# The combine phase of a graph layer: chunks of five row tiles, and row tiles one by one

## The chip, the cores and the metric

One core of a Trainium2 chip runs the kernel. The metric is the device time of one execution in microseconds (us). Lower is better. TensorE (PE) multiplies and transposes, VectorE (DVE), ScalarE (ACT) and GpSimd (POOL) work on rows, and SyncE (SP) issues most of the DMAs.

## The reference

A layer over 3125 nodes of 256 features: a graph attention, a linear attention over all nodes ("mix"), a residual, and a mixture of eight experts. What is computed around the change is the end of the first three and the choice of experts:

```python
xn = _layernorm(x)
# graph attention: agg (sums over edges of w*V), deg, V
msgs = jnp.where(deg[:, None, None] > 0, agg, V)
out = msgs.reshape(N, H * D) @ Wo + bo
y = out + xn
y = (y - mean(y)) / jnp.sqrt(var(y) + 1e-05) * gamma + beta
# linear attention: q, k, v in 8 heads of 32, context = k^T v
D_inv = 1.0 / jnp.maximum(jnp.einsum('bhnd,bhd->bhn', q, k_sum), 1e-06)
attn = jnp.einsum('bhnd,bhde->bhne', q, context) * D_inv[..., None]
mix = attn.reshape(N, C) @ Wproj.T + bproj
x = x + y + mix
xf = _layernorm(x)
logits = xf @ gate_w + gate_b
probs = jax.nn.softmax(logits, axis=-1)
top2_vals, top2_idx = jax.lax.top_k(probs, 2)
# out = x + sum over the two chosen experts of weight * FFN(xf)
```

## The kernel before

The program is a row of blocks, each with an instruction list written by hand for each engine, and with semaphores between engines: projection, edges, **combine**, routing, experts, and a final sum. Between blocks all engines meet. Only the combine block (`phase_combine`, L942 to L1257) is touched. The 3125 rows lie in 25 tiles (NT) of 128 rows, and the 25 tiles in 5 chunks (NC_) of CT_ = 5.

For one tile i the work is a chain over the engines:

- TensorE `mix(i)` multiplies q with the block-diagonal context into ps_a (L1205); VectorE `scale_mix(i)` takes the reciprocal of the sums (L1056) and writes the scaled tile AT (L1057).
- VectorE `messages(c)` divides the aggregated values by their sums for a chunk (L1048), after GpSimd's `empty_nodes(c)` has put in the values of nodes without edges (L1005, L1007; chunk 0 is done by VectorE, L1044 and L1045).
- TensorE `turn(i)` transposes message and AT (L1213, L1215), ScalarE copies the result to mT (L1152), TensorE `product(i)` multiplies with Wo and WP (L1223, eight weight loads).
- VectorE `head(i)` adds both products to Y (which holds the normed rows and a bias) and X (L1064, L1065) and takes the row statistics of Y (L1068).
- First norm, by chunks: `variance(c)` (L1077, L1080), the root on ScalarE (L1165), `inverse_deviation(c)` (L1087 to L1089), then ScalarE norms each row tile (L1168), GpSimd multiplies with gamma (`scale`, L1012), VectorE `residual(c)` adds Y to X for five tiles (L1095) and takes the statistics of X (L1098).
- Second norm, by chunks, in the same way with L1171, which overwrites Y; SyncE stores Y by chunks (L992).
- TensorE `gate_turn(j)` transposes the normed tile (L1230), ScalarE copies it (L1157), and `gate(j)` multiplies with the gate's weights (L1236), with a lag of GL = 15 tiles behind the loop.

At the end VectorE makes the softmax and picks the two largest of eight for all rows (L1126 to L1144). The order on each engine is that of its loop: on TensorE the loop at L1245, on VectorE the one at L1103, on ScalarE the one at L1173, and on GpSimd the one at L1016. An instruction whose semaphore is not there holds back all that stands behind it on its engine.

Of the kernel before, what the change touches and what calls it, by code (L numbers as in the profile page):

```python
# [941 lines left out]
def phase_combine(nc, sem, T, d):  # L942
# [4 lines left out]
    s_am, s_t, s_tc, s_pr, s_q, s_sq, s_a, s_rc, s_yn, s_yg, s_xf, s_xt, s_gt, s_gc, s_gp, s_res = (sem("cb_" + n) for n in  # L947
        ("mix_products", "turned", "turned_copied", "products", "added", "variance", "deviation", "inverse_deviation", "normed",
         "scaled", "second_normed", "rows_stored", "gate_turned", "gate_copied", "gate_products", "residuals"))
# [4 lines left out]
    X, rstd, nmr, QT, ACC, Y, VB = (T[n] for n in ("X", "rstd", "nmr", "QT", "ACC", "Y", "VB"))  # L954
# [16 lines left out]
    with nc.Block() as block:  # L971
# [24 lines left out]
        def _(pool):  # L996
# [19 lines left out]
            for c in range(NC_):  # L1016
                scale(c)
                if c + 3 < NC_:
                    empty_nodes(c + 3)

        @block.vector
        def _(v):
# [694 lines left out]
```

## Time and profile before

| what | us |
|---|---|
| median of 3 runs (lowest, highest) | 1329.26 (1327.82, 1331.74) |
| the profiled execution, its own time | 1328.79 |
| its span, first to last instruction | 1327.0 |
| busy: TensorE matmuls, its weight loads | 1111.3, 862.3 |
| busy: VectorE, ScalarE, GpSimd | 929.8, 812.6, 770.5 |

The span holds all blocks. The combine block begins at about 853.5 us of the span and ends at about 1017. A row of the timeline gives the start, the duration, the engine, the line, the operation with its output and inputs, and in brackets how long the engine stood idle before it and on what. Instructions of one engine overlap a little, so the distance between two starts says what an instruction costs its engine, and the duration says when its result is there.

### The profile page before, as it was taken

How to read it: one execution, taken by the hardware profiler on the slowest of the kernel's cores; microseconds unless marked ns; L12 is line 12 of the kernel's file. 1: busy time of each engine (PE TensorE's matmuls, PEld its weight loads, DVE VectorE, ACT ScalarE, POOL GpSimd, SP SyncE). 2: the span in 40 equal slices, each digit the busy share in tenths (PEclk: the TensorE clock that was granted, in tenths of full speed). 3: DMA queues.
4: the chain of work that ended last, by engine and by line, in shares of the span. 5: the costliest groups of instructions: out<-in, count | busy, mean ns of one | idle time of the engine just before them, and what ended most of it. 6: DMA issues, size and time to landing. Idle time of an engine off the chain costs nothing. (4 is left out here: it accounts for less than half of the span.)

```text
span 1327.0 us, 26813 instructions
## 1 busy us (share of the span) xinstructions
PE 1111.3 (84%) x7285; PEld 862.3 (65%) x7286; DVE 929.8 (70%) x2039; ACT 812.6 (61%) x2868; POOL 770.5 (58%) x853
## 2 busy tenths in 40 slices
PE   5999957999999999999999998476763699999950
PEld 3777734766666676767676666365652399999940
DVE  6677449999999999999999997446654612122116
ACT  3345401988888888888888888412451166766730
POOL 4766667777777777777777772035120744555520
PEclk9999976999999999999999999989975799999985
DMA  7332378888888888888888882290113612222218
GB/s 227 113 114 104 131 206 247 236 234 240 233 234 233 236 233 233 238 235 236 231 237 232 236 232 72 81 337 1 41 41 105 213 61 67 67 67 70 66 39 285
DMA packets 132431, 223.67 MB, mean 169 GB/s; under 512 B 25015, under 2 KB 88702, under 8 KB 132314
## 3 DMA queue, kind: packets, MB, share of 16 engines
q0 software_dynamic: 43456, 138.49, 35.9%
q1 hardware_dynamic: 88858, 83.76, 20.5%
q8 instruction: 57, 0.93, 0.3%
q14 instruction: 60, 0.49, 0.1%
HBM read 191.20 MB, written 30.97 MB: 167 GB/s over the span
## 5 line engine op out<-in xcount | busy, mean ns | idle before, releaser
L611 POOL DMA_INDIRECT KV<-kv,ixs x464 | 487.0, 1050 | 144.0 <-issue 140.1
L627 ACT ACTIVATE KV<-KV,WS 128x65 f32<-128x65 f32 x1792 | 453.5, 337 | 20.6 <-ACT RR L653 16.9
L719 PE MATMUL ps_o<-KV,PM 128*128 128x260 f32 x928 | 256.0, 398 | 24.2 <-DVE PM L817 12.1
L700 PE MATMUL ps_qe<-Q,PT 128*128 x1392 | 198.3, 281 | 8.6 <-DVE KV L806 7.8
L719 PEld LDWEIGHTS ps_o<-KV,PM 128*128 128x128 f32 x928 | 158.4, 190 | 68.1 <-issue 28.0
L700 PEld LDWEIGHTS ps_qe<-Q,PT 128*128 128x128 bf16 x1392 | 138.1, 100 | 57.6 <-issue 11.4
L725 PE MATMUL ps_o<-ACC,ident 128*128 x464 | 153.8, 413 | 0.0
L806 DVE TENSOR_TENSOR KV<-KV,ps_qe 128x512 f32<-128x512 f32 x232 | 148.5, 668 | 0.2
L799 DVE TENSOR_TENSOR KV<-KV,ps_u 128x1024 f32<-128x1024 f32 x116 | 139.6, 1204 | 8.8 <-DMA KV<-kv,ixs 8.7
L1536 DVE TENSOR_TENSOR YG<-ps_y,B 128x256 f32<-128x256 f32 x56 | 23.8, 425 | 168.3 <-PE ps_y L1510 168.3
L812 DVE TENSOR_REDUCE S<-KV 128x16 f32<-128x1024 f32 x116 | 139.4, 1202 | 2.0
L1453 ACT ACTIVATE HT<-ps_h,WB 128x128 f32<-128x128 f32 x224 | 82.4, 368 | 60.4 <-PE ps_h L1494 47.6
L635 ACT COPY ACC<-ps_o 128x260 f32 x232 | 84.5, 364 | 55.2 <-PE ps_o L725 52.0
L1494 PE MATMUL ps_h<-XT,WB 128*128 128x128 f32 x896 | 115.4, 283 | 0.0
L1424 POOL DMA_INDIRECT ytab<-YG,DX x56 | 55.4, 990 | 92.8 <-issue 83.1
L1494 PEld LDWEIGHTS ps_h<-XT,WB 128*128 128x128 f32 x896 | 105.9, 194 | 5.2 <-issue 2.2
L1510 PE MATMUL ps_y<-W,HT 128*128 x448 | 105.8, 379 | 0.0
L725 PEld LDWEIGHTS ps_o<-ACC,ident 128*128 128x128 f32 x464 | 76.7, 189 | 21.5 <-issue 9.7
L690 PE MATMUL ps_u<-rel,OT 64*128 64x64 bf16 x1392 | 61.1, 192 | 30.8 <-DVE OT L789 24.6
L1510 PEld LDWEIGHTS ps_y<-W,HT 128*128 128x128 f32 x448 | 80.9, 190 | 8.7
L690 PEld LDWEIGHTS ps_u<-rel,OT 64*128 64x128 bf16 x1392 | 49.9, 96 | 54.7 <-DVE OT L789 36.9
L817 DVE TENSOR_TENSOR PM<-iota_f,DC 128x512 f32<-128x512 f32 x116 | 78.3, 675 | 3.7 <-PE ps_o L719 3.7
(304 smaller groups left out, 1665.7 us busy)
## 6 DMA issues: line engine op xcount, KB each, us to landing
dlb<-dl_rows SPq DMA_DIRECT2D x116, 128.0 KB
W<-in_f_W_dram SPq DMA_DIRECT2D x16, 512.0 KB, 6.6
tyb<-ty_rows SPq DMA_DIRECT2D x116, 64.0 KB
KV<-kv,ixs POOLq DMA_INDIRECT x464
kv<-kvb SPq DMA_DIRECT2D x25, 258.0 KB, 2.5
xs_rows<-xs SPq DMA_DIRECT2D x25, 256.0 KB, 2.6
YF<-ytab SPq DMA_DIRECT2D x8, 640.0 KB, 9.1
VB<-kv SPq DMA_DIRECT2D x5, 650.0 KB, 8.3
```

The costliest lines, as they stand in the source:

```text
L611: pool.indirect_dma_start(kv[:, c % KR, n, :], None, d["kv"], bass.IndirectOffsetOnAxis(ap=T["ixs"][:, c % KR, n:n + 1], axis=0)).then_inc ...
L627: m = a.activation(part, part, ACT.Copy, scale=W[:, c % 2, s * H + h:s * H + h + 1])
L635: a.copy(ACC[:, bass.ds(at, A)], T["ps_o"][:, p % 2, 0:A]).then_inc(s_acc, 1)
L690: m = pe.matmul(T["ps_u"][:, h, k * D:(k + 1) * D], T["OT"][half, G_ // 2 % 2, k * P:(k + 1) * P], T["rel3"][half, n, :], start=(n == 0), ...
L700: m = pe.matmul(T["ps_qe"][:, p % 3, k, :], T["PT"][:, h, (p % 2 * 2 + k) * P:(p % 2 * 2 + k + 1) * P], T["Q3"][:, bass.ds(at + n * C, C)] ...
L719: m = pe.matmul(T["ps_o"][:, p % 2, 0:A], PM[:, p // 2 % 2, p % 2 * 2 + k, :], kv[:, c % KR, 2 * x + k, C:KVW], start=(k == 0), stop=False)
L725: pe.matmul(T["ps_o"][:, p % 2, 0:A], T["ident"][:, :], ACC[:, bass.ds(at, A)], start=False, stop=True).then_inc(s_o, 1)
L799: v.tensor_tensor(k, k, T["ps_u"][:, G_ % 2, 0:G * D].rearrange("p (s d) -> p s d", s=G).unsqueeze(2).broadcast_to([P, G, H, D]), ALU.add) ...
L806: v.tensor_tensor(k, k, T["ps_qe"][:, p % 3, :, :], ALU.mult).then_inc(s_mu, 1)
L812: v.tensor_reduce(S[:, c % 2, g * G * H:(g + 1) * G * H].rearrange("p (s h) -> p s h", h=H), keys(G_).rearrange("p s (h d) -> p s h d", h= ...
L1494: r = pe.matmul(T["ps_h"][:, m, 0:SLOTS], WB[:, u % 2, k * HID + m * P:k * HID + (m + 1) * P], XT[:, u % 2, k, :], start=(k == 0), stop=(k ...
L1510: r = pe.matmul(T["ps_y2"][:, (u % YB) * HB + w, 0:C], HT[:, u % 2, m, w * P:(w + 1) * P], T["W2"][:, bass.ds(at + m * C, C)], start=(m == ...
```

## The change

All norms of the combine block run by single tiles. The lags are numbers: in iteration i of each engine's loop, TensorE makes mix i+3, the gate's turn i-7, turn i+1, product i and gate i-7 (GL is 7 now). VectorE makes the message and AT of tile i+2, the first norm's inverse of tile i-2 (INV) and the second's of tile i-6 (INV2), and the head of tile i; the second statistics are those of tile i-4 (ST2) and are aggregated at i-5 (AG2). The addition of 1e-05 ahead of the root moves from VectorE into ScalarE's root, as its bias. The two instructions that made the offset are one. GpSimd adds Y to X for each tile right behind the scaling with gamma; before, VectorE did this for five tiles. Statistics and deviations of the two norms get tiles of their own.

```diff
     CT_ = 5
     NC_ = NT // CT_
-    GL = 3 * CT_
+    INV, ST2, AG2, INV2, GL = 2, 4, 5, 6, 7
...
-            def scale(c):
-                for i in tiles(c):
-                    pool.wait_ge(s_yn, i + 1)
-                    pool.tensor_tensor(Y[:, i, :], Y[:, i, :], T["gamma"][:, :], ALU.mult).then_inc(s_yg, 1)
+            def scale(t):
+                pool.wait_ge(s_yn, t + 1)
+                pool.tensor_tensor(Y[:, t, :], Y[:, t, :], T["gamma"][:, :], ALU.mult).then_inc(s_yg, 1)
+
+            def residual(t):
+                pool.wait_ge(s_yg, t + 1)
+                pool.wait_ge(s_q, t + 1)
+                pool.tensor_tensor(X[:, t, :], X[:, t, :], Y[:, t, :], ALU.add).then_inc(s_res, 1)
             empty_nodes(1)
             empty_nodes(2)
             pool.wait_ge(s_gw, 48)
-            for c in range(NC_):
-                scale(c)
-                if c + 3 < NC_:
-                    empty_nodes(c + 3)
+            for t in range(NT):
+                scale(t)
+                residual(t)
+                if t % CT_ == CT_ - 1 and t // CT_ + 3 < NC_:
+                    empty_nodes(t // CT_ + 3)
...
-            def messages(c):
-                vb, m = chunk(VB, c), chunk(acc3, c)
-                if c == 0:
-                    v.wait_ge(s_vt[c], 16)
-                    q(v.tensor_tensor(by_head(vb), by_head(vb), spread(iz, c, D + 1), ALU.mult))
-                    q(v.tensor_tensor(m, m, vb, ALU.add))
-                else:
-                    v.wait_ge(s_pv, 2 * c)
-                v.tensor_tensor(vb[:, :, 0:C].rearrange("p t (h d) -> p t h d", h=H), by_head(m)[:, :, :, 0:D], spread(dn, c, D),
-                                ALU.mult).then_inc(s_ms, 1)
...
+            def message(t):
+                wait(v, s_pv, 2 * (t // CT_))
+                v.tensor_tensor(VB[:, t, 0:C].rearrange("p (h d) -> p h d", h=H), acc3[:, t, :].rearrange("p (h d) -> p h d", h=H)[:, :, 0:D],
+                                dn[:, t, :].unsqueeze(2).broadcast_to([P, H, D]), ALU.mult).then_inc(s_ms, 1)
+
+            def mix_sums(i):
+
+                v.wait_ge(s_am, i + 1)
+                note(v.reciprocal(T["rd"][:, i % 2, :].rearrange("p (a h) -> p a h", a=2),
+                                  ps_a[:, i % 2, 0:264].rearrange("p (x h) -> p x h", h=4)[:, ::65, :]), "rd", i)
...
-            def residual(c):
-
-                v.wait_ge(s_yg, (c + 1) * CT_)
-                v.wait_ge(s_q, (c + 1) * CT_)
-                v.tensor_tensor(chunk(X, c), chunk(X, c), chunk(Y, c), ALU.add).then_inc(s_res, 1)
-                v.wait_ge(s_res, c + 1)
-                for t in tiles(c):
-                    v.bn_stats(T["stats2"][:, t, :], X[:, t, :]).then_inc(s_v, 1)
-                q.n += CT_
-
-            messages(0)
-            scale_mix(0)
-            for c in range(NC_ + 2):
-                for k in range(CT_):
-                    i = c * CT_ + k
-                    if i + 1 < NT:
-                        scale_mix(i + 1)
-                    if k == 0 and 1 <= c <= NC_:
-                        variance(c - 1)
-                    if k == 1 and 1 <= c <= NC_:
-                        inverse_deviation(c - 1)
-                    if k == 1 and c >= 2:
-                        residual(c - 2)
-                    if k == 2 and c >= 2:
-                        variance(c - 2)
-                    if k == 2 and c + 1 < NC_:
-                        messages(c + 1)
-                    if k == 3 and c >= 2:
-                        inverse_deviation(c - 2)
-                    if i < NT:
-                        head(i)
+            def row_statistics(t, rows, norm):
+                note(v.bn_stats(T["stats2"][:, norm, t % 2, :], rows[:, t, :]), "stats", norm, t)
+
+            def variance(t, norm, signal):
+                noted("stats", norm, t)
+                v.bn_aggr(T["mv2"][:, norm, t, :], T["stats2"][:, norm, t % 2, :]).then_inc(signal, 1)
+
+            def inverse(t, norm, deviation):
+                v.wait_ge(deviation, t + 1)
+                note(v.reciprocal(T["rs2"][:, norm, t:t + 1], T["rs2"][:, norm, t:t + 1]), "rs", norm, t)
+
+            def offset(t, norm, signal):
+                noted("rs", norm, t)
+                v.scalar_tensor_tensor(out=T["nm2"][:, norm, t:t + 1], in0=T["mv2"][:, norm, t, 0:1], scalar=-1.0, in1=T["rs2"][:, norm, t:t + 1],
+                                       op0=ALU.mult, op1=ALU.mult).then_inc(signal, 1)
...
+            first_messages()
+            for t in range(2):
+                message(t)
+                mix_sums(t)
+                scale_mix(t)
+            for i in range(NT + INV2 + 1):
+                if i + 2 < NT:
+                    mix_sums(i + 2)
+                if 0 <= i - INV < NT:
+                    inverse(i - INV, 0, s_a1)
+                if 0 <= i - INV2 < NT:
+                    inverse(i - INV2, 1, s_a2)
+                if i + 2 < NT:
+                    message(i + 2)
+                    scale_mix(i + 2)
+                if 0 <= i - INV < NT:
+                    offset(i - INV, 0, s_rc1)
+                if 0 <= i - INV2 < NT:
+                    offset(i - INV2, 1, s_rc2)
+                if 0 <= i - 1 < NT:
+                    variance(i - 1, 0, s_sq1)
+                if 0 <= i - AG2 < NT:
+                    variance(i - AG2, 1, s_sq2)
+                if i < NT:
+                    head(i)
+                if 0 <= i - ST2 < NT:
+                    v.wait_ge(s_res, i - ST2 + 1)
+                    row_statistics(i - ST2, X, 1)
+                if i < NT:
+                    noted("y", i)
+                    row_statistics(i, Y, 0)
...
-            for c in range(NC_ + 3):
-                for k in range(CT_):
-                    i = c * CT_ + k
-                    if i < NT:
-                        turned(i)
-                    if 1 <= c <= NC_:
-                        if k == 0:
-                            deviation(c - 1)
-                        if k == 1:
-                            a.wait_ge(s_rc, len(norms))
-                        if 1 <= k <= 3:
-                            for t in ((0, 1), (2, 3), (4,))[k - 1]:
-                                scale_row((c - 1) * CT_ + t)
-                    if 2 <= c < NC_ + 2:
-                        if k == 2:
-                            deviation(c - 2)
-                        if k == 3:
-                            a.wait_ge(s_rc, len(norms))
-                        if k >= 3:
-                            for t in ((0, 1), (2, 3, 4))[k - 3]:
-                                second_norm((c - 2) * CT_ + t)
-                    if i >= GL:
-                        gate_turned(i - GL)
...
+            def deviation(t, norm, variance, signal):
+                a.wait_ge(variance, t + 1)
+                a.activation(T["rs2"][:, norm, t:t + 1], T["mv2"][:, norm, t, 1:2], ACT.Sqrt, bias=T["eps"][:, 0:1]).then_inc(signal, 1)
...
+            turned(0)
+            for i in range(NT + GL + 1):
+                if 0 <= i - GL < NT:
+                    gate_turned(i - GL)
+                if i + 1 < NT:
+                    turned(i + 1)
+                if 0 <= i - INV < NT:
+                    scale_row(i - INV)
+                if 0 <= i - INV2 < NT:
+                    second_norm(i - INV2)
+                if 0 <= i - 1 < NT:
+                    deviation(i - 1, 0, s_sq1, s_a1)
+                if 0 <= i - AG2 < NT:
+                    deviation(i - AG2, 1, s_sq2, s_a2)
...
             def turn(i):
-                pe.wait_ge(s_ms, i // CT_ + 1)
+                pe.wait_ge(s_ms, i + 1)
                 pe.wait_ge(s_as, i + 1)
                 wait(pe, s_tc, i - 1)
                 for k in range(2):
@@ -1240,20 +1242,21 @@
             mix(0)
             mix(1)
             turn(0)
+            mix(2)
             pe.wait_ge(s_wo, 16)
             pe.wait_ge(s_wp, 16)
-            for i in range(NT + GL):
-                if i + 2 < NT:
-                    mix(i + 2)
+            for i in range(NT + GL + 1):
+                if i + 3 < NT:
+                    mix(i + 3)
+                if 0 <= i - GL < NT:
+                    gate_turn(i - GL)
                 if i + 1 < NT:
                     turn(i + 1)
-                if i >= GL:
-                    gate_turn(i - GL)
                 if i < NT:
                     product(i)
                 if i == GL:
                     pe.wait_ge(s_gw, 48)
-                if i >= GL:
+                if 0 <= i - GL < NT:
                     gate(i - GL)
```

The order of instructions, at three places. On **VectorE**, around a tile in the middle of the loop (ps_a is the mix, AT the scaled mix, VB the messages, Y and X the rows, mv and rstd the statistics). Before:

```order
L1064 TENSOR_TENSOR Y<-Y,ps_y 128x256
L1065 TENSOR_TENSOR X<-X,ps_y 128x256
L1068 BN_STATS stats<-Y 128x6
L1056 RECIPROCAL rd<-ps_a 128x8
L1057 SCALAR_TENSOR_TENSOR AT<-rd,ps_a 128x256
L1087 RECIPROCAL rstd<-rstd 128x5
L1088 TENSOR_TENSOR nmr<-mv,rstd 128x5
L1089 TENSOR_SCALAR nmr<-nmr 128x5
L1095 TENSOR_TENSOR X<-X,Y 128x1280
L1098 BN_STATS stats<-X 128x6 x5
L1064 TENSOR_TENSOR Y<-Y,ps_y 128x256
```

And of the change (rs and nm are the inverse deviations and offsets):

```order
L1071 RECIPROCAL rd<-ps_a 128x8
L1097 RECIPROCAL rs<-rs 128x1 x2
L1065 TENSOR_TENSOR VB<-ACC,dn 128x256
L1078 SCALAR_TENSOR_TENSOR AT<-rd,ps_a 128x256
L1101 SCALAR_TENSOR_TENSOR nm<-mv,rs 128x1 x2
L1093 BN_AGGR mv<-stats 128x2 x2
L1085 TENSOR_TENSOR Y<-Y,ps_y 128x256
L1086 TENSOR_TENSOR X<-X,ps_y 128x256
L1089 BN_STATS stats<-X 128x6
L1089 BN_STATS stats<-Y 128x6
```

Every tile now has the same rows, the message is one of 256 elements in each tile instead of one of 1280 in every fifth, the addition of 1280 elements is gone, and the AT ahead of the head of tile i is that of tile i+2, where it was that of tile i+1 (the rows do not tell the tile; the loops do).

On **TensorE**, one tile with its gate. Before:

```order
L1205 MATMUL ps_a<-MB,QT 128x132 x2
L1213 MATMUL ps_t<-ident,VB 128x128 x2
L1215 MATMUL ps_t<-ident,AT 128x128 x2
L1230 MATMUL ps_g<-ident,Y 128x128 x2
L1223 MATMUL ps_y<-Wo,mT 128x256 x2
L1223 MATMUL ps_y<-WP,mT 128x256 x2
L1236 MATMUL ps_s<-GW,gT 128x8 x2
```

And of the change:

```order
L1207 MATMUL ps_a<-MB,QT 128x132 x2
L1232 MATMUL ps_g<-ident,Y 128x128 x2
L1215 MATMUL ps_t<-ident,VB 128x128 x2
L1217 MATMUL ps_t<-ident,AT 128x128 x2
L1225 MATMUL ps_y<-Wo,mT 128x256 x2
L1225 MATMUL ps_y<-WP,mT 128x256 x2
L1238 MATMUL ps_s<-GW,gT 128x8 x2
```

The gate's turn stands ahead of the turn of message and AT, and the mix is that of tile i+3 instead of i+2. On **GpSimd**, the start of its list. Before:

```order
L1005 TENSOR_TENSOR VB<-VB,iz 128x1300
L1007 TENSOR_TENSOR ACC<-ACC,VB 128x1300
L1005 TENSOR_TENSOR VB<-VB,iz 128x1300
L1007 TENSOR_TENSOR ACC<-ACC,VB 128x1300
L1012 TENSOR_TENSOR Y<-Y,gamma 128x256 x5
L1005 TENSOR_TENSOR VB<-VB,iz 128x1300
L1007 TENSOR_TENSOR ACC<-ACC,VB 128x1300
```

And of the change:

```order
L1012 TENSOR_TENSOR Y<-Y,gamma 128x256
L1017 TENSOR_TENSOR X<-X,Y 128x256
L1012 TENSOR_TENSOR Y<-Y,gamma 128x256
L1017 TENSOR_TENSOR X<-X,Y 128x256
L1006 TENSOR_TENSOR VB<-VB,iz 128x1300
L1008 TENSOR_TENSOR ACC<-ACC,VB 128x1300
```

The pairs of 1300 elements stay four, two at the start and one each behind tiles 4 and 9; each scaling has an addition behind it.

## Rows read from the trace of the kernel before

**Rows 1.** Busy time by stage: stretch, its length, busy time (instructions) of each engine, clock, DMA.
```profile
853.50:869.30 15.80, 5.86 (x30) 5.44 (x31) 8.74 (x18) 1.17 (x2) 2.52 (x4) 0.68 0.96 322
869.30:975.90 106.60, 75.29 (x431) 65.83 (x431) 63.91 (x204) 35.94 (x76) 35.95 (x28) 0.97 0.29 96
975.90:1008.30 32.40, 22.53 (x93) 16.74 (x92) 11.10 (x43) 14.42 (x34) 4.06 (x5) 0.55 0.17 58
1008.30:1017.00 8.70, 0.00 (x0) 0.00 (x0) 7.04 (x20) 0.53 (x2) 0.10 (x1) 0.50 0.00 0
```
**Rows 2.** One line's instructions: the head's first addition; durations, first and last start.
```profile
L1064 DVE TENSOR_TENSOR Y<-Y,ps_y x25: 402/421/423, 869.3 to 975.9; 128x256 f32<-128x256 f32 x25
```
**Rows 3.** VectorE's waits in the combine block: for whom, total, times, longest.
```profile
DVE Y L1064 <- PE ps_y L1223: 44.2, 20, 4.2
DVE LG L1126 <- PE ps_s L1236: 16.4, 1, 16.4
```
**Rows 4.** Timeline, one tile with its gate, 948.2 to 952.6 us.
```profile
948.21 0.20 PEld L1213 LDWEIGHTS ps_t<-ident,VB 128*128 128x128 f32 x2 [1.06 <-issue]
...
948.59 0.25 PEld L1230 LDWEIGHTS ps_g<-ident,Y 128*128 128x128 f32 x2
...
948.81 0.73 PEld L1223 LDWEIGHTS ps_y<-Wo,mT 128*128 128x128 f32 x4
...
950.43 0.63 PEld L1236 LDWEIGHTS ps_s<-GW,gT 128*128 128x128 f32 x4
...
950.85 0.42 DVE L1064 TENSOR_TENSOR Y<-Y,ps_y 128x256 f32<-128x256 f32 x1 [2.21 <-PE ps_y L1223]
950.98 0.53 PEld L1205 LDWEIGHTS ps_a<-MB,QT 128*128 128x128 f32 x4
951.01 0.70 PE L1205 MATMUL ps_a<-MB,QT 128*128 128x132 f32 x4
951.19 0.41 DVE L1065 TENSOR_TENSOR X<-X,ps_y 128x256 f32<-128x256 f32 x1
...
951.85 0.19 DVE L1056 RECIPROCAL rd<-ps_a 128x8 f32<-128x8 f32 x1
...
952.08 0.42 DVE L1057 SCALAR_TENSOR_TENSOR AT<-rd,ps_a 128x256 f32<-128x256 f32 x1
952.57 0.20 PEld L1213 LDWEIGHTS ps_t<-ident,VB 128*128 128x128 f32 x2 [1.06 <-issue]
```
**Rows 5.** Timeline, the last two gates.
```profile
1005.21 1.02 PE L1236 MATMUL ps_s<-GW,gT 128*128 128x8 f32 x4 [0.46 <-ACT gT L1157]
...
1007.22 1.02 PE L1236 MATMUL ps_s<-GW,gT 128*128 128x8 f32 x4 [0.46 <-ACT gT L1157]
```
**Rows 6.** Timeline, two places where VectorE and GpSimd meet.
```profile
874.93 2.37 POOL L1005 TENSOR_TENSOR VB<-VB,iz 128x1300 f32<-128x1300 f32 x1 [2.25 <-DMA VB<-kv]
875.04 3.60 DVE L1048 TENSOR_TENSOR VB<-ACC,dn 128x1280 f32<-128x1280 f32 x1
...
925.32 2.94 POOL L1007 TENSOR_TENSOR ACC<-ACC,VB 128x1300 f32<-128x1300 f32 x1
...
925.86 2.41 DVE L1088 TENSOR_TENSOR nmr<-mv,rstd 128x5 f32<-128x5 f32 x1
```
**Rows 7.** Single lines: durations (shortest/median/longest), first and last start.
```profile
L1088 DVE TENSOR_TENSOR nmr<-mv,rstd x10: 164/166/2414, 894.4 to 991.5; 128x5 f32<-128x5 f32 x10
...
L1095 DVE TENSOR_TENSOR X<-X,Y x5: 1491/1493/1493, 915.5 to 984.4; 128x1280 f32<-128x1280 f32 x5
...
L1012 POOL TENSOR_TENSOR Y<-Y,gamma x25: 717/725/1278, 895.6 to 983.7; 128x256 f32<-128x256 f32 x25
```
**Rows 8.** ScalarE's norm and root in the combine block, grouped by line.
```profile
L1168 ACT ACTIVATE Y<-Y,nmr,rstd 128x256 f32<-128x256 f32 x25 | 14.0, 597 | 13.2 <-DVE nmr L1089 13.2
L1165 ACT ACTIVATE rstd<-rstd 128x5 f32<-128x5 f32 x10 | 2.1, 208 | 23.4 <-DVE rstd L1080 23.4
```
**Rows 9.** The store of the normed rows (L992), from issue to landing.
```profile
DMA to landing us min/median/max: 3.3/3.3/3.3
```

More of the change, by code:

```diff
@@ L946, in phase_combine @@
          "empty_nodes", "empty_added", "messages", "mix_scaled"))
[L947 to L949 removed]
+    s_am, s_t, s_tc, s_pr, s_q, s_sq1, s_a1, s_rc1, s_yn, s_yg, s_res, s_sq2, s_a2, s_rc2, s_xf, s_xt, s_gt, s_gc, s_gp, s_e = (sem("cb_" + n) for n in
+        ("mix_products", "turned", "turned_copied", "products", "residual_added", "variance", "deviation", "inverse_deviation", "normed",
+         "scaled", "residuals", "second_variance", "second_deviation", "second_inverse_deviation", "second_normed", "rows_stored",
+         "gate_turned", "gate_copied", "gate_products", "gate_exponents"))
     CT_ = 5
     NC_ = NT // CT_
[L952 removed]
+    INV, ST2, AG2, INV2, GL = 2, 4, 5, 6, 7
     s_vt, s_xr = ([sem(f"cb_{n}{c}") for c in range(NC_)] for n in ("v_rows", "q_and_residual_rows"))
[L954 removed]
+    X, QT, ACC, Y, VB = (T[n] for n in ("X", "QT", "ACC", "Y", "VB"))
     ps_a, ps_t2, ps_y, ps_g, mT, gT, AT, MB = (T[n] for n in ("ps_a2", "ps_t2", "ps_y", "ps_g", "mT", "gT", "AT", "MB"))
@@ new lines, in _, with note, noted, first_messages @@
+            at = {}
+            def note(ins, *key):
+                ins.then_inc(s_v, 1)
+                q.n += 1
+                at[key] = q.n
+            def noted(*key):
+                v.wait_ge(s_v, at[key])
+            def first_messages():
+                vb, m = chunk(VB, 0), chunk(acc3, 0)
+                v.wait_ge(s_vt[0], 16)
+                q(v.tensor_tensor(by_head(vb), by_head(vb), spread(iz, 0, D + 1), ALU.mult))
+                q(v.tensor_tensor(m, m, vb, ALU.add))
+            def message(t):
+                wait(v, s_pv, 2 * (t // CT_))
+                v.tensor_tensor(VB[:, t, 0:C].rearrange("p (h d) -> p h d", h=H), acc3[:, t, :].rearrange("p (h d) -> p h d", h=H)[:, :, 0:D],
+                                dn[:, t, :].unsqueeze(2).broadcast_to([P, H, D]), ALU.mult).then_inc(s_ms, 1)
@@ L1069, in head @@
-                q.n += 1
-            norms = []
-            def variance(c):
-                v.wait_ge(s_v, q.n)
-                for t in tiles(c):
-                    v.bn_aggr(T["mv2"][:, t, :], T["stats2"][:, t, :]).then_inc(s_v, 1)
-                q.n += CT_
-                v.wait_ge(s_v, q.n)
-                v.tensor_scalar(rstd[:, c * CT_:(c + 1) * CT_], T["mv2"][:, c * CT_:(c + 1) * CT_, 1], EPS, None, ALU.add).then_inc(s_sq, 1)
-            def inverse_deviation(c):
-                t0, t1 = c * CT_, (c + 1) * CT_
-                norms.append(c)
-                v.wait_ge(s_a, len(norms))
-                q(v.reciprocal(rstd[:, t0:t1], rstd[:, t0:t1]))
-                q(v.tensor_tensor(nmr[:, t0:t1], T["mv2"][:, t0:t1, 0], rstd[:, t0:t1], ALU.mult))
-                v.tensor_scalar(nmr[:, t0:t1], nmr[:, t0:t1], -1.0, None, ALU.mult).then_inc(s_rc, 1)
@@ L1128, in _ @@
             q(v.tensor_reduce(mx[:, :], LG[:, :, :], AX.X, ALU.max))
-            v.tensor_tensor(LG[:, :, :], LG[:, :, :], b3(mx), ALU.subtract).then_inc(s_sq, 1)
-            v.wait_ge(s_a, len(norms) + 1)
+            v.tensor_tensor(LG[:, :, :], LG[:, :, :], b3(mx), ALU.subtract).then_inc(s_e, 1)
+            v.wait_ge(s_e, 2)
             q(v.tensor_reduce(mx[:, :], LG[:, :, :], AX.X, ALU.add))
@@ L1199, in _ @@
+            a.wait_ge(s_e, 1)
+            a.activation(T["LG"][:, :, :], T["LG"][:, :, :], ACT.Exp).then_inc(s_e, 1)
         @block.tensor
```

38 lines of the change are left out of this document (13 added, 25 removed).

## Prediction

> **What bounds the kernel now.** I began with the busy time of each engine by stage. The combine phase has four stretches [rows 1]: 15.8 us of loading, 106.6 us from the first to the last tile's product, 32.4 us after the last product, and 8.7 us of softmax and top-2, which VectorE does alone. TensorE works 75.3 us of the 106.6 at a granted clock of 0.97, and 22.5 us of the 32.4 at 0.55. The 25 heads run from 869.3 to 975.9 [rows 2], so the 24 intervals between them take 4.44 us each. The wait list says where VectorE loses time: 44.2 us on the products of L1223 and 16.4 us on the last gate [rows 3].
>
> The timeline of one tile shows why [rows 4]. The head of a tile starts at 950.85, VectorE adds, adds, takes statistics and only then, at 952.08, scales the next mix tile (AT). TensorE, whose next turn needs that AT, stands until 952.57. Then come turn, gate turn and product again, and the next head. This is a closed ring: head, AT, turn, product, head. Its period is the start of one turn to the next, 952.57 - 948.21 = 4.36 us, in which TensorE loads weights for only part of the time. Nothing in the ring is saturated.
>
> After the last head, the trace shows the other loss: 15 gates are still to do, because the gate runs 15 tiles behind. They follow one another at 1007.22 - 1005.21 = 2.01 us [rows 5], at a granted clock that is mostly the lower level (1.2 GHz): TensorE turns, ScalarE copies, TensorE multiplies. The last ends at 1007.22 + 1.02 = 1008.24, and VectorE's softmax begins at 1008.3.
>
> **The change, part by part.** (1) *The ring is cut.* In the new order VectorE makes the AT of tile i+2 ahead of the head of tile i, and TensorE's mix runs one tile further ahead. Turn i+2 no longer waits for head i. What is late next is TensorE itself. Its cost per tile from the starts of its weight loads in [rows 4]: turn 948.59 - 948.21 = 0.38, gate turn 0.22, product 950.43 - 948.81 = 1.62, gate 950.98 - 950.43 = 0.55, and mix between 0.53 (its loads) and 0.70 (its matmuls), for which I take 0.62, the middle, since loads and matmuls overlap. That is 3.39 us with a gate and 2.62 without. The gate now runs seven tiles behind, so 7 of the 24 intervals are without and 17 with a gate: 7 x 2.62 + 17 x 3.39 = 18.3 + 57.6 = 75.9 us.
>
> (2) *VectorE must fit beneath it.* Per tile it issues six instructions of 256 elements (message, AT, two adds, two statistics), one every 951.19 - 950.85 = 0.34 us: 2.04 us. The reciprocal of the mix sums costs 0.23 (952.08 - 951.85). Six one-column instructions (two inverses, two offsets, two aggregations) cost between nothing and 0.17 each (the median of L1088, [rows 7]): together 2.3 to 3.3, below 3.39. The small instructions grow in number, since each was issued for five tiles at once; TensorE's work hides them, and without that cover they would cost up to 1.0 us per tile, 25 us.
>
> (3) *GpSimd adds the residual.* One scaling of 256 elements takes 0.73 [rows 7], so scaling and residual take some 1.5 us of a 3.39 us tile. VectorE sheds the 1280-element add of 1.49 us per five tiles [rows 7]. GpSimd is on no path here while it keeps up: besides the two it has four pairs of 1300-element instructions in the phase, 2.37 and 2.94 us each [rows 6], or 21 us, so that its sum is 25 x 1.5 + 21 = 59 us in some 100.
>
> (4) *The price of (3) is a lock.* Rows show that a VectorE instruction with two operands in SBUF and a GpSimd instruction do not run together. The message of 1280 elements began at 875.04 just after a GpSimd instruction and took 3.60 [rows 6], where an add of the same size takes 1.49 [rows 7]; the five-element multiply of L1088 began at 925.86 in a GpSimd add and took 2.41 [rows 6] against a median of 0.17 [rows 7]. In the new order each tile has a message and two offsets that read two SBUF tensors. I expect the short GpSimd instructions to do little harm: they start when ScalarE has normed a row, about 0.6 us after the offset [rows 8], and by the next message VectorE has the head and two statistics to do, none of which has two SBUF operands. The four long pairs are different. Two of them lie on the first tiles, as before, and two come after tiles 4 and 9. Each pair can hold VectorE for nothing (if it has slack) up to 2.37 + 2.94 = 5.3 us. I take 2.9, one long instruction waited out, which is between the two single blocks seen (2.1 and 2.2 us) and the whole pair: 4 x 2.9 = 11.6 us, with 0 and 21 as ends.
>
> The Trainium skill, SBUF — State Buffer, section "Who interferes with whom", says that a VectorE instruction with two SBUF inputs and a GpSimd instruction that reads SBUF exclude each other for the whole of an instruction, whichever starts first; by this the offsets, a form of instruction that no row has with both inputs in SBUF, would be held as the multiply of L1088 was. By that rule the sum stands as it is; if only the messages were held, half of the 11.6 us would go and the time would be some 6 us lower.
>
> (5) *The start.* TensorE runs one more mix (about 0.7 us) ahead of the first product, so the first head comes at about 870.0. ScalarE was busy 35.9 + 14.4 us in the two stretches [rows 1]; 50 roots of 0.21 [rows 8] in place of 10 make it 59 us, or 2.3 per tile, below TensorE's.
>
> (6) *The end.* After the last head, seven gates are left instead of fifteen, each behind a second norm that goes round through VectorE and ScalarE. A round there is root 0.21, inverse 0.17, offset 0.17, with both norms 1.2, and hops: about 1.9 us, and 1.4 once only the second norm is left [rows 7, 8]. If TensorE falls to 1.2 GHz again, the gates' own 2.01 us counts. I take 7 x 2.01 + 0.4 for the drain = 14.5 us; ends 12 and 18. The last store of rows lands 3.3 us after its issue [rows 9] and lies under the 8.6 us of softmax.
>
> **The sum.** 870.0 + 75.9 + 11.6 + 14.5 = 972.0 for the start of the softmax, against 1008.3: 36.3 us less. The profiled execution took 1328.79 us, which leaves 1292.5. The median of the three runs is 1329.26, 0.5 higher, so my forecast for the median is **1293.0 us**. Routing, experts and the final sum are untouched and only begin earlier.
>
> **The rivals.**
> *Locks hidden.* TensorE is a tile ahead, and VectorE's blocks vanish in its slack; the end is the latency chain of 12 us. Then 870.0 + 75.9 + 12 = 957.9, or 50.4 less: 1279. For it speaks that VectorE has up to 1 us of slack per tile; against it that the blocks seen in the trace were passed straight on to the next head. I give 0.13.
>
> *VectorE becomes the bound.* If every message meets one short GpSimd instruction, and the small instructions cost their full 0.17, VectorE needs 3.3 + 0.73 = 4.0 us per tile: 870.0 + 24 x 4.0 + 11.6 + 14.5 = 992.1, 16.2 less: 1313. The longer instructions of GpSimd for the residual speak for it; that they start only after the offset speaks against. 0.12, most of it for something milder, near 1305.
>
> *Slower: the lock in turns.* GpSimd and VectorE could fall into step, so that message and both offsets each wait out one 0.73 us instruction, and the end runs in the same step. VectorE then needs 3.3 + 3 x 0.73 = 5.5 us per tile: 870.0 + 24 x 5.5 + 14.5 = 1016.5 even with nothing for the long pairs, 8.2 more: 1337. The point from which this decides is a tile time of (1008.3 - 870.0 - 14.5) / 24 = 5.2 us with the long pairs inside. GpSimd has only two short instructions per tile, so three waits per tile need a queue of work behind it; that it was busy only 36.0 of the 106.6 us [rows 1] speaks against. 0.04. The same page and section of the Trainium skill would allow it, since it lets either engine block the other in full.
>
> *The change does nothing to the ring.* If a wait I took for satisfied (turn on the message, or the statistics on GpSimd's residual) closes a new ring of the old length, only the shorter end is left: 870.0 + 106.6 + 14.5 = 991.1, 17.2 less: 1312. The lag of four tiles between head and second statistics makes that unlikely. 0.06; no change within 0.3%, 0.02.
>
> **How the numbers follow.** The forecast has 0.63, with 1283 to 1302 as its own bounds: the long pairs at 1.5 to 20 us, or the tail at 12 to 18, not both at an end together. The rivals add a part on each side, and the range from 1283 to 1309 leaves out about 2 in 10: half of the hidden locks (0.07), what of the bound VectorE lies above 1309 (0.03), the old ring (0.06), and the two cases near and above the old time (0.06). About 0.3%, 4 us, is what a measurement of this kernel can tell from no change. Faster by more 0.94; within it 0.02; slower 0.04.
>
> **What would show it.** Right: heads about 3.4 us apart from tile 7 on with TensorE's weight loads nearly gapless; VectorE waiting on products only shortly; two longer intervals where GpSimd's 1300-element instructions run; seven gates after the last head, and the softmax starting near 972. Wrong: messages or offsets of 0.7 us and more on most tiles (the lock), TensorE still waiting on AT at each turn (the ring), or a tail over 18 us.

## The result, and the profile after

The changed kernel took 1291.31 us in the median of eight runs (1290.44 to 1292.47), the kernel before 1328.54 beside it (1327.43 to 1331.74). The ratio is 0.9717 with a 95% interval of 0.9706 to 0.9727: 37.2 us less, where 36.3 were forecast. The profiled execution took 1294.14 us, 2.8 above that median; its span is 1292.4.

Busy time by stage, to lay beside [rows 1], with the same columns:

```profile
853.50:871.40 17.90, 7.21 (x34) 6.11 (x32) 10.83 (x24) 1.54 (x3) 3.50 (x5) 0.71 0.92 305
871.40:958.40 87.00, 78.60 (x475) 70.85 (x475) 71.96 (x286) 51.69 (x126) 50.73 (x51) 0.94 0.36 120
958.40:973.80 15.40, 10.98 (x45) 7.96 (x45) 6.36 (x31) 9.96 (x25) 4.34 (x6) 0.58 0.25 83
973.80:982.40 8.60, 0.00 (x0) 0.00 (x0) 7.03 (x20) 0.52 (x2) 0.01 (x1) 0.50 0.02 7
```

The stretch from the first to the last head fell from 106.6 to 87.0 us, the end from 32.4 to 15.4. TensorE now works 90% of the loop. The softmax takes what it took.

VectorE's waits, to lay beside [rows 3]:

```profile
DVE Y L1085 <- PE ps_y L1225: 15.1, 17, 3.0
...
DVE LG L1139 <- PE ps_s L1238: 4.1, 1, 4.1
```

44.2 us of waiting on products became 15.1, and the wait for the last gate 4.1 for 16.4.

Where nothing disturbs it, TensorE's weight loads for one tile follow one another like this (timeline):

```profile
930.36 0.53 PEld L1207 LDWEIGHTS ps_a<-MB,QT 128*128 128x128 f32 x4
930.81 0.25 PEld L1232 LDWEIGHTS ps_g<-ident,Y 128*128 128x128 f32 x2
931.03 0.25 PEld L1215 LDWEIGHTS ps_t<-ident,VB 128*128 128x128 f32 x2
931.25 0.25 PEld L1217 LDWEIGHTS ps_t<-ident,AT 128*128 128x128 f32 x2
931.47 0.73 PEld L1225 LDWEIGHTS ps_y<-Wo,mT 128*128 128x128 f32 x4
...
933.09 0.63 PEld L1238 LDWEIGHTS ps_s<-GW,gT 128*128 128x128 f32 x4
933.64 0.53 PEld L1207 LDWEIGHTS ps_a<-MB,QT 128*128 128x128 f32 x4
```

No row has idle time in brackets. From mix to mix it is 933.64 - 930.36 = 3.28 us, and eight intervals in a row, from the head at 923.67 to that at 949.91, have this length. TensorE is the bound there, as the forecast said; in [rows 4] the same engine stood before each turn.

The loop also has bad places. This is the one behind tile 9, where GpSimd's last long pair runs:

```profile
912.11 2.37 POOL L1006 TENSOR_TENSOR VB<-VB,iz 128x1300 f32<-128x1300 f32 x1
...
912.38 2.38 DVE L1065 TENSOR_TENSOR VB<-ACC,dn 128x256 f32<-128x256 f32 x1
...
914.55 2.99 POOL L1008 TENSOR_TENSOR ACC<-ACC,VB 128x1300 f32<-128x1300 f32 x1
914.68 0.41 DVE L1078 SCALAR_TENSOR_TENSOR AT<-rd,ps_a 128x256 f32<-128x256 f32 x1
915.01 2.62 DVE L1101 SCALAR_TENSOR_TENSOR nm<-mv,rs 128x1 f32<-128x1 f32 x2
...
917.71 0.38 DVE L1085 TENSOR_TENSOR Y<-Y,ps_y 128x256 f32<-128x256 f32 x1
...
918.74 0.69 PE L1232 MATMUL ps_g<-ident,Y 128*128 128x128 f32 x2 [2.81 <-ACT Y L1182]
...
919.86 1.40 PEld L1225 LDWEIGHTS ps_y<-Wo,mT 128*128 128x128 f32 x4
...
921.35 1.62 PEld L1225 LDWEIGHTS ps_y<-WP,mT 128*128 128x128 f32 x4
```

The message, 0.41 us by itself, starts 0.27 us into GpSimd's multiply and ends 0.28 us behind it. The two offsets behind it wait out the add. The head, ready since about 914, starts at 917.71. The second norm on ScalarE stands behind the offset, so TensorE stands 2.81 us at the gate's turn. After that the product's loads take 1.40 + 1.62 us instead of 0.73 + 0.84: the stretch from 896.7 to 923.7 has a granted clock of 0.87, the one from 923.7 to 958.4 has 1.00. The heads of this place are 6.86 and 5.96 us apart.

The clock fell once more, early in the loop, where a message held by the second pair made AT late and with it the mix that waits for this AT (the interval of 4.44 us between the heads of 882.16 and 886.60):

```profile
882.02 0.80 PE L1207 MATMUL ps_a<-MB,QT 128*128 128x132 f32 x4 [2.00 <-DVE AT L1078]
...
883.26 1.40 PEld L1225 LDWEIGHTS ps_y<-Wo,mT 128*128 128x128 f32 x4
...
884.75 1.41 PEld L1225 LDWEIGHTS ps_y<-WP,mT 128*128 128x128 f32 x4
```

The whole set of messages and offsets of the changed kernel (shortest, median, longest):

```profile
L1065 DVE TENSOR_TENSOR VB<-ACC,dn x25: 399/407/2379, 862.0 to 951.4; 128x256 f32<-128x256 f32 x25
...
L1101 DVE SCALAR_TENSOR_TENSOR nm<-mv,rs x50: 145/153/2546, 876.2 to 969.5; 128x1 f32<-128x1 f32 x50
```

Most meet nobody. The few that meet a long GpSimd instruction carry the price.

### The profile page after: what moved, and what is told of

It is laid out like the page before. It is cut to its first block and busy times, and to the rows that moved or that the text cites. A ratio compares the mean times of both kernels' runs of the same rounds, so it can differ in the third digit from the quotient of the medians.

```text
span 1292.4 us, 26974 instructions
## 1 busy us (share of the span) xinstructions
PE 1105.7 (86%) x7285; PEld 859.4 (66%) x7286; DVE 936.8 (72%) x2115; ACT 823.6 (64%) x2908; POOL 786.1 (61%) x878
```

## The experiments

Twelve kernels ran, each beside the kernel before on one chip. Ratios are to the kernel before, so that kernels of different jobs can be compared; the changed kernel has 0.9717.

| kernel | ratio (95% interval) | median us |
|---|---|---|
| e1: gate lag 15 | 0.9802 (0.9785 to 0.9820) | 1300.83 |
| e2: AT behind the head | 1.0077 (1.0057 to 1.0097) | 1337.83 |
| e3: kernel before, ring cut alone | 0.9807 (0.9789 to 0.9825) | 1301.17 |
| e4: without the two late pairs | 0.9674 (0.9657 to 0.9692) | 1283.88 |
| e5: residual on VectorE | 0.9768 (0.9752 to 0.9785) | 1298.67 |
| e6: mix two ahead | 0.9715 (0.9699 to 0.9732) | 1291.68 |
| e7: pairs in pieces | 0.9650 (0.9634 to 0.9667) | 1282.00 |
| e8: lags one shorter | 0.9740 (0.9720 to 0.9760) | 1294.73 |
| e9: pieces, lags shorter | 0.9654 (0.9640 to 0.9667) | 1280.58 |
| e10: pieces, gate behind | 0.9640 (0.9626 to 0.9653) | 1278.71 |
| e11: pieces, both | 0.9652 (0.9639 to 0.9665) | 1280.36 |
| e12: pieces, turn early | 0.9704 (0.9690 to 0.9717) | 1286.07 |

**e1, the lag alone undone.**

```diff
-    INV, ST2, AG2, INV2, GL = 2, 4, 5, 6, 7
+    INV, ST2, AG2, INV2, GL = 2, 4, 5, 6, 15
```

> The gate runs 15 tiles behind again, all else as in the changed kernel. Theory (the end costs what is left of gates, 2.01 us each): 15 gates after the last head instead of 7, 8 x 2.01 = 16 us more, and 8 intervals of the loop without a gate, 0.5 to 0.75 us less each: 10 to 12 us slower than the changed kernel, 1301 to 1303. Rival (the end is the chain of norms, the gates follow in its shadow): within 3 us of 1291.

0.9802, so 0.0085 x 1328.5 = 11.3 us of the gain hang on the lag. The loop became shorter (80.5 us, since fewer gates lie in it) and the end longer (30.7). The tail's term holds.

**e2, the ring closed again, by the order on VectorE.** The mix stays three ahead.

```diff
                     message(i + 2)
-                    scale_mix(i + 2)
...
                     row_statistics(i, Y, 0)
+                if i + 2 < NT:
+                    scale_mix(i + 2)
```

> VectorE makes the AT of tile i+2 at the end of iteration i, behind the head, instead of ahead of it; all else as in the changed kernel. Theory (the old loop was a ring head, AT, turn, product): the ring is back, 4 x 0.34 + 0.46 + 0.44 + 1.62 + 0.4 = 4.3 us per tile against 3.28 in the steady stretch, about 1 us on most of 24 tiles: 1308 to 1314. Rival (the loop got shorter because VectorE lost the long instructions): within 4 us of 1291.

1.0077: slower than the kernel before, far from what I expected. The timeline of one tile:

```profile
952.45 0.42 DVE L1085 TENSOR_TENSOR Y<-Y,ps_y 128x256 f32<-128x256 f32 x1 [4.11 <-PE ps_y L1226]
...
953.78 0.40 DVE L1078 SCALAR_TENSOR_TENSOR AT<-rd,ps_a 128x256 f32<-128x256 f32 x1
...
954.33 0.69 PE L1208 MATMUL ps_a<-MB,QT 128*128 128x132 f32 x4 [1.57 <-DVE AT L1078]
...
955.71 1.92 PE L1226 MATMUL ps_y<-Wo,mT 128*128 128x256 f32 x4
...
957.41 1.67 PE L1226 MATMUL ps_y<-WP,mT 128*128 128x256 f32 x4
...
959.12 0.42 DVE L1085 TENSOR_TENSOR Y<-Y,ps_y 128x256 f32<-128x256 f32 x1 [4.11 <-PE ps_y L1226]
```

The ring is longer than the old one. The mix three ahead overwrites a buffer that the AT of tile i+1 is read from, so it waits for that AT, and it stands first in TensorE's iteration: all of TensorE's work of a tile lies in the ring, and 1.57 us of standing with it. (The row of 954.33 shows that wait. No run has AT behind the head and the mix two ahead in the changed loop, so what the longer lead alone adds isn't measured.) The second reason is the clock. Busy time by stretch:

```profile
915.80:925.80 10.00, 6.85 (x46) 6.32 (x45) 5.13 (x27) 4.65 (x14) 2.92 (x5) 1.00 0.00 0
932.40:959.10 26.70, 20.41 (x92) 17.88 (x90) 13.45 (x52) 9.37 (x24) 11.30 (x11) 0.74 0.03 9
```

Two tiles in 10.0 us (4.99 each) at a granted clock of 1.00, four in 26.7 (6.67 each) at 0.74, with the same stop in each tile. I had expected a ring of the old length at the full clock.

**e3, the ring cut alone, in the kernel before.** Norms by chunks, residual on VectorE, lag 15 stay.

```diff
...
-                    if i + 1 < NT:
-                        scale_mix(i + 1)
+                    if i + 2 < NT:
+                        scale_mix(i + 2)
...
-                if i + 2 < NT:
-                    mix(i + 2)
+                if i + 3 < NT:
+                    mix(i + 3)
```

> The kernel before with one thing of the change: the mix one tile further ahead and the AT of tile i+2 ahead of the head of tile i; norms by chunks, residual on VectorE and the gate's lag of 15 stay. Theory: the loop falls from 106.6 us to about 3.4 us per tile plus the long VectorE instructions, 85 to 92 us, and the end stays at 32 us: 15 to 20 us faster than before, 1309 to 1314. Rival (the ring only opens with the tile-by-tile norms): within 5 us of 1328.5.

0.9807, more than I expected, and the same as e1 (0.9802). The ring alone gives 25.6 us of the 37.2. Its stages say how:

```profile
868.40:948.40 80.00, 71.90 (x428) 63.00 (x426) 59.89 (x202) 35.07 (x76) 35.44 (x27) 0.98 0.38 124
948.40:980.80 32.40, 22.85 (x93) 16.90 (x92) 11.10 (x43) 14.40 (x34) 4.05 (x5) 0.54 0.18 59
```

The loop is 80.0 us, and its first ten intervals are mostly 2.62 us, with the chunked norms between them. The end is the old 32.4. So norms by single tiles and GpSimd's residual together add nothing measurable at lag 15. By the code they are what permits the short lag, which brings the other 11 us: in the kernel before, ScalarE's second norm of a chunk's first tile stands 13 iterations behind that tile. No run tries a short lag with chunks.

**e4, GpSimd's pairs for chunks 3 and 4 left out** (the values of nodes without edges in those chunks are not put in).

```diff
-                if t % CT_ == CT_ - 1 and t // CT_ + 3 < NC_:
-                    empty_nodes(t // CT_ + 3)
...
```

> The changed kernel without GpSimd's two pairs of 1300-element instructions behind tiles 4 and 9, which put in the values of nodes without edges for the rows of chunks 3 and 4; that part is left out. Theory (each pair holds VectorE's message and offsets, and by this TensorE, whose clock falls after the second): the intervals of 4.76, 3.90, 3.67, 6.86 and 5.96 us become 3.28 each, 8.8 us less: 1282 to 1284, and the granted clock stays at 1.00 from tile 7 on. Rival (VectorE's slack hides the pairs): within 2 us of 1291.

0.9674: 0.0043 x 1328.5 = 5.7 us in the median, less than the 8.8 expected (1283.88 lies in the expected range only as the kernel before took 1326.77 beside it, not 1328.5). In the profiles the loop is 948.24 - 869.62 = 78.6 us against 87.0: 8.4 us for two pairs. Part of that may be peculiar to the one execution of the changed kernel, which took 2.8 us more than its median.

**e5, the residual back on VectorE**, tile by tile.

```diff
-                residual(t)
...
-                    v.wait_ge(s_res, i - ST2 + 1)
-                    row_statistics(i - ST2, X, 1)
+                    v.wait_ge(s_yg, i - ST2 + 1)
+                    t = i - ST2
+                    v.tensor_tensor(X[:, t, :], X[:, t, :], Y[:, t, :], ALU.add).then_inc(s_res, 1)
+                    v.wait_ge(s_res, t + 1)
+                    row_statistics(t, X, 1)
```

> The changed kernel with the residual back on VectorE, one tile at a time (256 elements, 0.42 us, ahead of the second norm's statistics); GpSimd keeps gamma and the long pairs. Theory (TensorE sets the pace at 3.28 us per tile with a gate, VectorE's 2.3 becomes 2.7 and stays below it): 1290 to 1293 us beside 1291.3 for the changed kernel. Rival (VectorE is near the bound, and GpSimd's addition is what made the change work): 7 tiles without a gate and 17 with one pay 0.3 to 0.4 us each, 1296 to 1301. Rival (GpSimd's addition itself costs, by holding VectorE's messages and offsets): 2 to 5 us faster, 1286 to 1289.

0.9768, 6.8 us slower than the changed kernel: the theory missed, and the time lies in the first rival's range. The steady stretch:

```profile
934.50:958.50 24.00, 23.52 (x153) 21.33 (x153) 22.57 (x99) 16.93 (x43) 5.12 (x7) 1.00 0.17 56
```

Heads are 3.43 us apart, not 3.28, so a tile pays 0.15 us and not the rival's 0.3 to 0.4. Most of the rest of the loss is the first late pair, where the heads are 7.04 and 5.34 us apart instead of 4.76 and 3.90. My 2.7 took the new add at 0.42; the timeline shows what it takes:

```profile
944.87 0.59 ACT L1184 ACTIVATE Y<-X,nm,rs 128x256 f32<-128x256 f32 x1
...
945.04 0.73 POOL L1012 TENSOR_TENSOR Y<-Y,gamma 128x256 f32<-128x256 f32 x1 [2.70 <-ACT Y L1180]
...
945.39 0.66 DVE L1131 TENSOR_TENSOR X<-X,Y 128x256 f32<-128x256 f32 x1
...
945.51 0.20 PEld L1234 LDWEIGHTS ps_g<-ident,Y 128*128 128x128 f32 x2
...
948.16 0.42 DVE L1084 TENSOR_TENSOR Y<-Y,ps_y 128x256 f32<-128x256 f32 x1 [0.17 <-PE ps_y L1227]
```

It has two inputs in SBUF and starts inside GpSimd's scaling of a later tile, so it is held to that one's end. With 0.66 instead of 0.42 the seven tiles of the stretch need 22.57 / 7 = 3.22 us of VectorE each. That is still less than 3.43: VectorE waits 0.17 us for each product, and TensorE, which needs 3.28, starts the gate's turn (945.51) right behind the second norm (944.87 + 0.59 = 945.46). As these rows read, the longer list on VectorE makes the offset late, with it ScalarE's second norm, and with that the gate's turn: a ring again, in which neither engine is full. No run tests this.

**e6, the mix two ahead** on TensorE, AT still ahead of the head.

```diff
-                if i + 3 < NT:
-                    mix(i + 3)
+                if i + 2 < NT:
+                    mix(i + 2)
```

> The changed kernel with the mix two tiles ahead on TensorE, as in the kernel before, while VectorE still scales the mix of tile i+2 ahead of the head of tile i. Theory (the ring is cut by the order on VectorE; TensorE's mix of tile i+2 ends about 1.2 us after the product before it, while VectorE spends 1.3 us on that product's head and statistics, so nobody waits): 1290 to 1294 us beside 1291.3. Rival (the third tile of lead is needed: VectorE waits for the mix in each of 22 iterations by some 0.5 us, and the head behind it is late): 1300 to 1305. Rival (all of the gain comes from the lead on TensorE): the ring of 4.36 us is back, 1310 or more.

0.9715 against 0.9717: no difference. The third tile of lead buys nothing here; the order on VectorE cuts the ring.

**e7, the pairs in pieces**: the same work, one tile (260 elements) per instruction.

```diff
...
-                if t % CT_ == CT_ - 1 and t // CT_ + 3 < NC_:
-                    empty_nodes(t // CT_ + 3)
+                if t + 10 < NT:
+                    empty_node(t + 10)
```

> The changed kernel with GpSimd's long pairs (1300 elements per instruction) cut into pairs of one tile (260 elements, some 0.5 and 0.6 us); chunk 1's five stand ahead of the loop, the other fifteen one behind each tile's residual. All work of the kernel is done. Theory (a hold costs only what exceeds VectorE's idle time of its tile, 0.3 to 1 us, so long holds cost and short ones are absorbed): the four intervals of 4.8, 3.9, 6.9 and 6.0 us behind tiles 4 and 9 come down to about 3.3 and 1 to 2 us come off the start: 1281 to 1286 us beside 1291.3. Rival (VectorE pays GpSimd's time with the port whatever its pieces): 1290 to 1293. Rival (GpSimd, with 1.46 us of gamma and residual and 1.3 of a pair per tile and VectorE's instructions in between, becomes late, and the second norm with it): 1295 to 1300.

0.9650, the theory: 0.0067 x 1328.5 = 8.9 us less than the changed kernel. Messages and pieces of this kernel, each line's durations:

```profile
L1071 DVE TENSOR_TENSOR VB<-ACC,dn x25: 373/658/830, 860.0 to 938.1; 128x256 f32<-128x256 f32 x25
...
L1020 POOL TENSOR_TENSOR VB<-VB,iz x20: 612/620/903, 866.5 to 921.3; 128x260 f32<-128x260 f32 x20
...
L1023 POOL TENSOR_TENSOR ACC<-ACC,VB x20: 730/735/801, 867.5 to 922.0; 128x260 f32<-128x260 f32 x20
```

More messages are held than before (median 658 ns for 407), yet none takes more than 0.83 us. That is some 0.4 us above its own 0.41, and VectorE has 0.72 us of waiting in each tile of the steady stretch of the changed kernel to hide it in. GpSimd's total even rises: 20 x (0.62 + 0.74) = 27 us for 21. The stages:

```profile
869.70:945.00 75.30, 74.20 (x475) 67.39 (x473) 64.88 (x286) 51.89 (x126) 57.10 (x80) 1.00 0.42 137
945.00:960.40 15.40, 10.33 (x46) 7.48 (x45) 6.34 (x31) 9.96 (x25) 4.35 (x6) 0.65 0.25 83
```

The loop is 75.3 us at a granted clock of 1.00, against 87.0 at 0.94, with TensorE busy for 74.2 us of it. Two things differ here: the pairs are short, and they are spread over the tiles. No run has one without the other. But the five pairs of chunk 1 still run one behind another, from 866.52 to 873.93, and the messages among them take 0.37, 0.48 and 0.80 us, where beside the first long pair of the changed kernel one took 2.36.

**e8, lags of 3, 4, 5, 6**, and **e9**, the same on the pieces.

```diff
-    INV, ST2, AG2, INV2, GL = 2, 4, 5, 6, 7
+    INV, ST2, AG2, INV2, GL = 2, 3, 4, 5, 6
```

> The changed kernel with the second norm's statistics, sums and scaling and the gate each one tile earlier (lags 3, 4, 5, 6 for 4, 5, 6, 7). Theory (the tail is a count of gates at 2.0 us; one gate moves into the loop at 0.66 us): 1.3 us less, 1289 to 1291 beside 1291.3. Rival (the residual on GpSimd is not there in time with one tile less, above all behind the long pairs, so VectorE waits for it and the head behind it is late): 1294 to 1305.

> The pairs cut into tiles (1282.0 us beside a kernel before of 1329.5) together with the lags of 3, 4, 5, 6. Theory (the shorter lags by themselves lost 2 to 3 us because the long pair stood between a tile's gamma and the residual that VectorE waited for, and with short pieces that wait is gone): one gate less in the tail at 2.0 us for 0.66 us in the loop, 1.3 us less than with the pieces alone, 1280 to 1281.5. Rival (the residual on GpSimd is late whatever the pair's length, since GpSimd now does 2.9 us of work per tile): 1284 to 1290.

e8 came out at 0.9740, slower if anything (the intervals touch). My rival named the wrong wait: the trace shows no wait of VectorE for the residual. What moved is where the long pair behind tile 4 meets VectorE:

```profile
892.42 2.37 POOL L1006 TENSOR_TENSOR VB<-VB,iz 128x1300 f32<-128x1300 f32 x1
...
892.63 2.44 DVE L1065 TENSOR_TENSOR VB<-ACC,dn 128x256 f32<-128x256 f32 x1
...
895.33 2.61 DVE L1101 SCALAR_TENSOR_TENSOR nm<-mv,rs 128x1 f32<-128x1 f32 x2
```

In the changed kernel this message had begun at 893.45, before the pair at 894.01. The multiply held only the offsets (2.05 us), and the add the next message (1.65). Here it begins 0.21 us after the pair, the multiply holds the message and the add the offsets; the two heads are 6.91 and 6.02 us apart instead of 4.76 and 3.90. What a long instruction costs depends on which of the two starts first. With the pieces, e9 (0.9654) equals e7: the loss is gone, and the gain of a gate less in the tail is not seen either.

**e10, the gate one iteration behind its turn; e11, with the short lags as well.**

```diff
-                if 0 <= i - GL < NT:
-                    gate(i - GL)
+                if 0 <= i - GL - 1 < NT:
+                    gate(i - GL - 1)
```

> The pairs cut into tiles, lags as in the changed kernel, and on TensorE each gate one iteration behind its turn, so that the next tile's turn runs while ScalarE copies. Theory (the tail's 2.01 us per gate are turn 0.67, wait, copy 0.37, wait, gate 1.02 one after the other; with the gate behind, turn and gate together take 1.7 us on TensorE and the copy is covered, over seven or eight gates, one of which is now more in the tail): 1 to 2 us less than 1282.0, 1280 to 1281. Rival (ScalarE's order, copy, second norm and root of one tile before those of the next, holds the pitch of the tail at 1.9 to 2.0 us, and the eighth gate is added): 1282 to 1283.

> Pieces, lags of 3, 4, 5, 6 and the gate one iteration behind its turn, together. If both edits hold: 1278.5 to 1280. If only the lags do: 1280 to 1281.5; if neither: 1282 or more.

In the profile of e10 the last gates start 1.65 us apart (951.69, 953.34, 954.98) instead of 2.01, and the end is 14.0 us instead of 15.4:

```profile
951.69 0.86 PE L1244 MATMUL ps_s<-GW,gT 128*128 128x8 f32 x4
...
953.34 0.86 PE L1244 MATMUL ps_s<-GW,gT 128*128 128x8 f32 x4
...
954.98 0.86 PE L1244 MATMUL ps_s<-GW,gT 128*128 128x8 f32 x4
```

The ratio of 0.9640 is the lowest of all, but its interval overlaps that of e7, so the gain of some 1 us is shown by the trace and not by the times. e11 (0.9652) doesn't add to it.

**e12, the gate's turn in the iteration of its second norm**, on pieces and short lags. ScalarE's copy of it moves along.

```diff
-                if 0 <= i - GL < NT:
-                    gate_turn(i - GL)
...
                     product(i)
+                if 0 <= i - INV2 < NT:
+                    gate_turn(i - INV2)
```

> Pieces and lags of 3, 4, 5, and the gate's turn behind the product of the iteration that scales its tile (one iteration earlier), its copy last in ScalarE's iteration, the gate one iteration behind. Theory (one more gate moves from the tail into the loop): 1 to 1.5 us less than the pieces with the short lags, 1278.5 to 1280. Rival (TensorE now waits at the turn for ScalarE's second norm of the same iteration, and the product behind the next mix is late): 1284 to 1295.

0.9704, 6.6 us slower than e9: the theory missed, and the rival came true. Heads are mostly 3.72 us apart, as the turn waits for the norm of the same iteration:

```profile
921.14 0.20 PEld L1238 LDWEIGHTS ps_g<-ident,Y 128*128 128x128 f32 x2 [0.62 <-ACT Y L1188]
...
924.86 0.20 PEld L1238 LDWEIGHTS ps_g<-ident,Y 128*128 128x128 f32 x2 [0.61 <-ACT Y L1188]
```

TensorE stands 0.6 us per tile, and 924.86 - 921.14 = 3.72. The lag between norm and gate is what hides that norm.

## Why the prediction was right, and where its terms were off

The time came out as forecast and the mechanism with it, but several terms of the sum were off by 1 to 2 us and made up for one another, and that the number came within 1.7 us is in part luck. The undisturbed floor of the loop is read from the intervals of the changed kernel and of e4 and e10: six of 2.62 us, one of 3.67, fifteen of 3.28, and two near the end of 2.88 and 2.35 that lack the mix or the turn. That is 15.7 + 3.7 + 49.2 + 5.2 = 73.8 us.

- **The ring** (step 1) is shown from both sides: e3 does this alone and takes 25.6 us off, e2 undoes it alone and loses everything. The step put the cut down to AT ahead of the head and to the mix one tile further together. Only the first does it (e6), and where the first is missing, the mix waits for AT and the ring gets longer (e2).
- **TensorE's tile** (step 1) was 3.39 and is 3.28 us. The pitches of the rows above are mix 0.45, gate's turn 0.22, turn 0.44, product 1.62, gate 0.55. For the mix the middle between loads and matmuls (0.62) was too much, since its matmuls run on under the next loads; the turn's 0.38 was a little short. With the short last intervals, 75.9 us became 73.8.
- **VectorE beneath it** (step 2) held: from 930.2 to 949.9, six tiles, it works 15.37 us, 2.56 each, between the 2.3 and 3.3 of the step. Its margin is small: with one more instruction of 256 elements the pace is 3.43 us (e5).
- **GpSimd keeps up** (step 3): VectorE's waits show none for its residual. But what the residual there gains lies in the room that it makes on VectorE for single tiles: 6.8 us in the changed kernel (e5), while e3, with chunks and the residual on VectorE, is as fast as e1.
- **The lock** (step 4) was to cost 4 x 2.9 = 11.6 us; the loop has 87.1 - 73.8 = 13.3 above its floor. The even price per pair is what missed, and a term for the clock is what lacked. The first two pairs lengthen four intervals by 15.2 - 4 x 2.62 = 4.8 us together, the one behind tile 4 costs 2.1, the one behind tile 9 costs 6.3, more than its own 5.4 us, since the slower clock of the next product comes on top. Twice a product's loads took 1.40 + 1.62 and 1.40 + 1.41 us instead of 0.73 + 0.84, so 1.45 + 1.24 = 2.7 of the 13.3 us are the clock's. e8 shows that the same pair costs 2.1 or, counted in the same way, 3.54 + 6.91 + 6.02 + 3.50 - 3.67 - 3 x 3.28 = 6.5 us as its start falls after or before that of a message. That the price is that of long holds is shown by e7: all of GpSimd's work is kept, in short instructions, and 8.9 us come back.
- The offsets are held too (2.62 us in the row of 915.01). The Trainium skill, SBUF — State Buffer, section "Who interferes with whom", says that a VectorE instruction with two SBUF inputs and a GpSimd instruction that reads SBUF exclude each other for a whole instruction, and that the order of issue decides which one waits. The traces agree: AT, which has one input in PSUM, took its usual 0.41 us at 914.68 under the same add of GpSimd, and the message at tile 4 was held by the multiply where it started 0.21 us behind it (e8), and not where it started 0.56 us ahead (the changed kernel).
- **The start** (step 5) was to be 0.7 us later and is 1.0: from the block's first VectorE instruction to the first head 871.36 - 854.62 = 16.7 us, before 869.3 - 853.6 = 15.7. The other 1.0 us by which the head of 871.36 missed 870.0 came from the blocks ahead of it.
- **The end** (step 6) was 14.5 and is 15.3: gates 2.01 us apart as in [rows 5], the first of them further apart, behind second norms that go round VectorE and ScalarE.

So the start was 1.4 us too early, TensorE 2.1 too long, the lock 1.7 too cheap and the end 0.8 too short: 972.0 by the sum, 973.8 in the profile. The profiled execution is thus 1.6 us longer than the 1292.5 of the sum, and as it lies 2.8 above the median, the forecast of 1293.0 is 1.7 above the median.

What stays open: the medians put the two late pairs at 5.7 us and the one profiled execution at 8.4; how the holds fall in the other executions isn't seen. The smaller parts of the change (the gate's turn ahead of the turn, the 1e-05 as a bias of ScalarE's root, one instruction for the offset) have no run of their own.

## What to carry to other kernels

Draw the ring first: name the instruction that closes it, and move that one on its in-order engine ahead of what it doesn't need; more lead elsewhere changed nothing here (e6). Then look for long instructions that share a resource with an engine that has a little slack per tile: cut to the length of that slack and spread, the same work cost little (e7: a loop of 75.3 us above a floor of 73.8), and the price no longer hung on where it started (e9). A lag shorter by N moves N items out of the drain at the end into the loop, and is worth N times the difference of what an item costs in each (e1: 11.3 us for 8 gates). It is worth it only down to the lag that hides the chain ahead of the item (e9, e12).

## What was not expected of the hardware

The clock made a stop dearer than its length. In e2 every tile had the same stop of 1.57 us ahead of the mix, yet the ring took 4.99 us at a granted clock of 1.00 and 6.67 at 0.74, in one and the same loop: there the product's matmuls took 1.92 and 1.67 us instead of 1.03 each, which is the lower of the two levels (1.2 and 2.4 GHz). In the changed kernel the level fell after TensorE had stood 2.81 us at the gate's turn, and the loads of the product behind it took 3.0 us instead of 1.6.
